# Splitting VectorE's weight subtraction into four column parts (recommendation model, one core)

## The chip, the cores and the metric

The kernel runs on one NeuronCore of a Trainium2 chip. The metric is device time in microseconds, the median of several executions, lower is better. Engines are called as the profile calls them: PE (TensorE matmul), PEld (its weight loads), DVE (VectorE), ACT (ScalarE), POOL (GpSimd), SP (the engine that issues the plain DMAs).

## The reference

A DLRM forward pass for a batch of 512 samples, all in float32:

```
x = relu chain of 13(16) -> 512 -> 256 -> 128        # bottom MLP
emb = 26 rows of 128 per sample, gathered from 26 tables of 12500 rows
feats = [x, emb]                                      # 27 vectors of 128
pair  = feats . feats^T, upper triangle               # 351 numbers per sample
y = [x, pair, 0] -> 1024 -> 1024 -> 512 -> 256 -> 1   # top MLP, relu between
```

## The kernel before

**Tiles.** The batch is four tiles of 128 samples, and each tile two halves of 64 (eight halves, k = 0 to 7).

**Gathers.** POOL issues 104 indirect DMAs (line 308), 13 per half. Each fetches 128 rows of 128 floats into a slot of a ring of 31 slots (`rows`), by 128 row numbers that it reads from a column of `row_index` in SBUF. Gather c waits until the transposes of gather c - 31 are done, and otherwise POOL issues one after the other.

**Banks.** The 13 gathers of a half form four banks of 4, 3, 4 and 2 gathers; bank u is bank u mod 4 of half u div 4. PE waits for the whole bank to land and transposes its gathers into PSUM (`turned`, line 377). ACT (lines 500, 501) and DVE (lines 612 to 616) copy even and odd banks into `feats`. Two banks make a chunk: 8 steps of the pair products on PE (line 391, `dots_ps`), which ACT and DVE copy to `dot`. DVE and ACT then place the pairs (line 637 is a masked copy) and split them into a high and a low part.

**Top layers.** The first three top layers are computed with operands split in two: a high part that is the value cast to the fp32r format, and a low part that is the value minus the high part. Three of the four products of parts are taken (line 434). Weights of these layers are 30 pieces of 128x512, in 15 units of two pieces; with the unit for the bottom output's rows there are 16 units. SP loads the raw weights in six transfers. For each unit ACT casts `w_raw` to `w_hi` (line 489), and DVE subtracts: `w_lo = w_raw - w_hi` (line 590), one instruction over 128 partitions and 1024 columns, both inputs in SBUF. PE waits for a unit with the semaphore `w_lo_ready` the first time that it uses it, in the first batch tile.

**Order.** The order of work on PE, ACT and DVE is written out by hand, step by step. On DVE units 0 to 15 stand between copies of banks and chunks, placements and drains of accumulators, for example `unit(8); unit(9); turn(0, 1); unit(10); unit(11)`; some of them directly behind one another. DVE takes its steps strictly in that order. On PE the banks stand between the pieces of the top layers; a bank that has not landed holds all that comes behind it. The last step per batch tile is a 256-wide layer (line 409) and a dot product on DVE (lines 683 to 688), after which SP writes 128 results (line 293).

Of the kernel before, what the change touches and what calls it, by code (L numbers as in the profile page):

```python
# [7 lines left out]
F32 = mybir.dt.float32  # L8
# [3 lines left out]
ALU = mybir.AluOpType  # L12
# [48 lines left out]
WIDE = 512  # L61
# [15 lines left out]
UNIT = 2  # L77
UNITS = 1 + SPLIT // UNIT
TRANSFERS = [1, 3, 2, 2, 4, 4]
TRANSFER_AT = [sum(TRANSFERS[:d]) for d in range(len(TRANSFERS) + 1)]  # L80

LATE_PIECES = 10
# [46 lines left out]
def dlrm(nc, cat, dense, emb, bottom_w, top_w, top_w3, constants, bias0, rest, out):  # L129
# [20 lines left out]
    with ctx:  # L150
        def sb(name, shape, dt=F32):
            return ctx.enter_context(nc.sbuf_tensor(name, shape, dt))

        def sem(name):
            return ctx.enter_context(nc.semaphore(name))
# [29 lines left out]
        w_lo = sb("w_lo", [P, SPLIT, WIDE], F32R)  # L185
# [33 lines left out]
        bottom_loaded = [sem(f"bottom{n}_loaded") for n in range(2)]  # L219
        weights_loaded = [sem(f"weights{d}_loaded") for d in range(len(TRANSFERS))]  # L220
        w3_loaded = sem("w3_loaded")
# [4 lines left out]
        w_hi_ready, w_lo_ready = sem("w_hi_ready"), sem("w_lo_ready")  # L226
# [28 lines left out]
        def flat(x):  # L255
            return x.rearrange("p a c -> p (a c)")

        def high(p, n):

            late = p - (SPLIT - LATE_PIECES)  # L260
            return w_hi_early[:, p:p + n, :] if late < 0 else w_hi_late[:, late:late + n, :]

        def unit_high(u):
            return flat(wb_hi[:, :, :] if u == 0 else high((u - 1) * UNIT, UNIT))

        def unit_at(bottoms, tops, u):
            return flat(bottoms[:, :, :] if u == 0 else tops[:, (u - 1) * UNIT:u * UNIT, :])
# [7 lines left out]
        def _(sp):  # L275
# [6 lines left out]
            width = UNIT * WIDE  # L282
            for d, n in enumerate(TRANSFERS):
                u = TRANSFER_AT[d]
                to = flat(wb_raw[:, :, :] if d == 0 else w_raw[:, (u - 1) * UNIT:(u - 1 + n) * UNIT, :])
# [184 lines left out]
        def _(act):  # L470
# [12 lines left out]
            def unit(u):  # L483
                act.wait_ge(weights_loaded[max(d for d in range(len(TRANSFERS)) if TRANSFER_AT[d] <= u)], 16)
                if (u - 1) * UNIT >= SPLIT - LATE_PIECES:

                    act.wait_ge(group_done, N_BOTTOM)
                    act.wait_ge(act_taken, N_BOTTOM)
                nc.scalar.copy(unit_high(u), unit_at(wb_raw, w_raw, u)).then_inc(w_hi_ready, 1)
# [74 lines left out]
        def _(dve):  # L564
# [22 lines left out]

            def unit(u):
                dve.wait_ge(w_hi_ready, u + 1)
                nc.vector.tensor_tensor(unit_at(wb_lo, w_lo, u), unit_at(wb_raw, w_raw, u), unit_high(u).bitcast(F32), ALU.subtract)\  # L590
                  .then_inc(w_lo_ready, 1)

            def first(k):
                return nc.vector.tensor_copy(feats[:, k % 2, :, :, 0].rearrange("d i s -> d s i"),
# [104 lines left out]

            indices()  # L700
            bank(1); unit(0); first_half(); unit(1); unit(2); bank(3)
            split_bottom(); unit(3); bottom_part(0, 0); chunk(0); chunk(1); bottom_part(0, 1)
            bottom_part(1, 0); unit(4); bank(5); place(0); bottom_part(1, 1); bottom_part(2, 0)
            bank(7); bottom_part(2, 1); bottom_part(3, 0); chunk(2); split(0); chunk(3)
            unit(5); bank(9); place(1); bottom_part(3, 1); split(1); unit(6)
# [144 lines left out]
```

## Time and profile before

| | |
|---|---|
| median of 3 runs | 201.77 us (201.45 to 202.61) |
| the profiled execution's own time | 201.98 us |
| its span (first to last instruction) | 200.2 us |
| PE busy | 172.6 us, 86% of the span |
| POOL busy | 106.7 us, 53% |
| DVE busy | 95.9 us, 48% |
| ACT busy | 77.5 us, 39% |
| DVE subtractions of line 590 | 16 of 1.2 us each, between 21.5 and 82.2 us |

The profile is of one execution. The difference between its own time and the span, 1.8 us, lies around the first and last instruction. Times in the rows are microseconds from the span's start, and means are nanoseconds.

### The profile page before, as it was taken

The page shows a single profiled execution, that of the slowest core. Times are in us where ns is not written, and L with a number is a line of the kernel's source. Part 1 is how long each engine was busy: PE and PEld are TensorE (multiplying, and loading weights), DVE is VectorE, ACT ScalarE, POOL GpSimd, SP SyncE. Part 2 cuts the span into 40 slices and gives each one's busy share as a digit, 9 for nine tenths or more (in the row PEclk, how much of TensorE's full clock was granted, in tenths as well). Part 3 has the DMA queues.
Part 4 walks back from the last instruction along what each step waited for, and adds up shares of the span by engine and source line. Part 5 has one row for each costly group of instructions (what it writes and reads, how often), then busy time and mean ns, then how long its engine had stood idle before and what let it go on. Part 6 is the DMA issues. An engine that isn't in the chain of part 4 may idle for free.

```text
span 200.2 us, 2532 instructions
## 1 busy us (share of the span) xinstructions
PE 172.6 (86%) x908; PEld 140.3 (70%) x908; DVE 95.9 (48%) x197; ACT 77.5 (39%) x150; POOL 106.7 (53%) x108
## 2 busy tenths in 40 slices
PE   3999688494999999599999699999989999999910
PEld 1334387393888788498898479889868888889800
DVE  1000668836868897455372544737270853313220
ACT  1435939145347936253163125423362412111100
POOL 2777877877787877777777777777200000000000
PEclk9999969979589999889999999999999999999996
DMA  4999999511112112121226222221100000000000
GB/s 110 336 401 401 413 406 393 158 46 48 52 45 57 38 39 52 49 53 52 50 57 46 16 93 52 57 55 51 34 5 0 0 2 0 3 0 0 0 0 0
DMA packets 5708, 18.37 MB, mean 92 GB/s; under 512 B 2464, under 2 KB 2720, under 8 KB 4928
## 3 DMA queue, kind: packets, MB, share of 16 engines
q1 hardware_dynamic: 2368, 11.39, 15.0%
q0 software_dynamic: 3328, 6.82, 13.8%
q8 instruction: 7, 0.11, 0.3%
q14 instruction: 5, 0.04, 0.1%
HBM read 18.21 MB, written 0.00 MB: 91 GB/s over the span
## 4 chain that ended last, share of the span: by engine, by line
PE 41%; POOL 32%; DMA 12%; issue 10%; DVE 1%
POOL rows L308 32%; PE acc L434 25%; DMA rows<-emb,row_index 11%; PE dots_ps L391 8%; PE turned L443 4%; PE acc L409 3%; PE turned L377 2%; DMA cat_i<-cat 1%; DVE vectors L685 0%; DVE vectors L683 0%; DVE drained L676 0%; DVE logits L688 0%; DVE row_f L569 0%; DVE row_index L572 0%; DVE wrap L567 0%
## 5 line engine op out<-in xcount | busy, mean ns | idle before, releaser
L308 POOL DMA_INDIRECT rows<-emb,row_index x104 | 106.5, 1024 | 34.9 <-issue 27.7
L434 PE MATMUL acc<-w_lo,xt_hi 128*128 128x512 f32 (+1 forms) x104 | 38.5, 375 | 0.0
L391 PEld LDWEIGHTS dots_ps<-feats 128*128 128x128 f32 x256 | 36.2, 223 | 1.1 <-issue 0.5
L391 PE MATMUL dots_ps<-feats 128*128 128x108 f32 x256 | 36.6, 305 | 0.0
L377 PE MATMUL turned<-consts,rows 128*128 128x128 f32 x104 | 18.3, 296 | 14.7 <-DMA rows<-emb,row_index 14.7
L500 ACT COPY feats<-turned 128x512 f32<-128x512 f32 x16 | 17.1, 1068 | 33.8 <-PE turned L377 33.7
L612 DVE COPY feats<-turned 128x256 f32<-128x256 f32 x16 | 9.9, 620 | 41.2 <-PE turned L377 41.2
L377 PEld LDWEIGHTS turned<-consts,rows 128*128 128x128 f32 x104 | 13.2, 152 | 20.9 <-DMA rows<-emb,row_index 18.8
L434 PE MATMUL acc<-w_hi,xt_hi 128*128 128x512 f32 x56 | 23.1, 413 | 0.0
L542 ACT ACTIVATE xt_hi<-turned 128x512 fp32r<-128x512 f32 x16 | 9.6, 599 | 34.1 <-PE turned L443 34.1
L434 PEld LDWEIGHTS acc<-w_lo,xt_hi 128*128 128x128 f32 x104 | 19.6, 189 | 3.1
L434 PE MATMUL acc<-w_hi_late,xt_hi 128*128 128x512 f32 (+1 forms) x48 | 17.0, 366 | 0.0
L695 DVE SCALAR_TENSOR_TENSOR xt_lo<-turned,xt_hi 128x512 fp32r<-128x512 f32 x16 | 10.8, 688 | 11.3 <-ACT xt_hi L542 11.0
L434 PE MATMUL acc<-w_hi,xt_lo 128*128 128x512 f32 x56 | 15.9, 400 | 0.0
L637 DVE COPY_PREDICATED pairs<-consts,dot 32x192 f32<-32x192 uint32 x40 | 14.8, 369 | 1.7 <-ACT pairs L521 0.8
L627 DVE COPY dot<-dots_ps 32x216 f32<-32x216 f32 x32 | 12.1, 380 | 7.0 <-PE dots_ps L391 6.4
L676 DVE TENSOR_TENSOR drained<-acc,vectors 128x512 f32<-128x512 f32 (+1 forms) x13 | 8.4, 648 | 14.1 <-PE acc L434 14.0
L509 ACT COPY dot<-dots_ps 32x216 f32<-32x216 f32 x32 | 10.6, 332 | 9.7 <-PE dots_ps L391 9.4
L443 PE MATMUL turned<-consts,drained 128*128 128x128 f32 x80 | 12.2, 278 | 0.3 <-DVE drained L676 0.3
L590 DVE TENSOR_TENSOR w_lo<-w_raw,w_hi 128x1024 fp32r<-128x1024 f32 x10 | 11.9, 1213 | 0.0
L434 PEld LDWEIGHTS acc<-w_hi,xt_hi 128*128 128x128 f32 x56 | 10.5, 188 | 1.9
L434 PE MATMUL acc<-w_hi_late,xt_lo 128*128 128x512 f32 (+1 forms) x48 | 11.7, 359 | 0.0
(55 smaller groups left out, 212.7 us busy)
## 6 DMA issues: line engine op xcount, KB each, us to landing
w_raw<-top_w SPq DMA_DIRECT2D x2, 2048.0 KB, 23.7
w_raw<-top_w SPq DMA_DIRECT2D x2, 1024.0 KB, 13.6
rows<-emb,row_index POOLq DMA_INDIRECT x104, 2.7
w_raw<-top_w SPq DMA_DIRECT2D x1, 1536.0 KB, 11.1
vectors<-rest SPq DMA_DIRECT2D x1, 1024.5 KB, 28.3
w_bottom<-bottom_w SPq DMA_DIRECT2D x1, 640.0 KB, 4.2
wb_raw<-top_w SPq DMA_DIRECT2D x1, 512.0 KB, 5.7
bias_all<-bias SPq DMA_DIRECT2D x1, 512.0 KB, 7.0
```

What stands on the lines that cost most here:

```text
L308: pool.indirect_dma_start(rows[:, c % ROW_RING, :], None, emb, bass.IndirectOffsetOnAxis(ap=row_index[:, c:c + 1], axis=0),).then_inc(gath ...
L377: tr = pe.transpose(turned[:, n % 2, g, :], rows[:, c % ROW_RING, :], ident[:, :])
L391: mm = pe.matmul(dots_ps[:, n % 2, x, 0:GROUP * NF], feats[:, k % 2, i, :, :].rearrange("p s f -> p (s f)"), feats[:, k % 2, i, :, 0:NF], ...
L434: op = pe.matmul(acc[:, n % 2, 0:width_of(b, g)], x, w, start=i == 0, stop=i == len(steps) - 1)
L443: tr = pe.transpose(turned[:, n % 2, m, :], drained[:, (b * 5 + g) % 2, m * P:(m + 1) * P], ident[:, :])
L500: nc.scalar.copy(to[:, FIRST_AT:NF, :, :], source)
L509: op = nc.scalar.copy(dot[0:QUAD, :, s, c * CHUNK:(c + 1) * CHUNK], dots_ps[QUAD * s:QUAD * s + QUAD, n % 2, :, s * NF:(s + 1) * NF].rearr ...
L590: nc.vector.tensor_tensor(unit_at(wb_lo, w_lo, u), unit_at(wb_raw, w_raw, u), unit_high(u).bitcast(F32), ALU.subtract)\
L612: op = nc.vector.tensor_copy(part_of(k, j // 2)[:, THEN_AT:THEN_AT + THEN_TABLES, :, :], bank_rows(n, 2))
L627: op = nc.vector.tensor_copy(dot[0:QUAD, :, s, c * CHUNK:(c + 1) * CHUNK], dots_ps[QUAD * s:QUAD * s + QUAD, n % 2, :, s * NF:(s + 1) * NF ...
L637: return nc.vector.copy_predicated(pairs[QUAD * q:QUAD * q + QUAD, :, :], mask[0:QUAD, m:m + KT].unsqueeze(2).to_broadcast([QUAD, KT, HALF ...
L695: nc.vector.scalar_tensor_tensor(out=xt_lo[layer][:, m, :].rearrange("p m i -> p (m i)"), in0=turned[:, n % 2, :, :].rearrange("p m i -> p ...
```

## The change

The subtraction of a unit is issued as four instructions of 256 columns each, over the same 1024 columns in order. Only the last of the four increments `w_lo_ready`, and only the first waits for `w_hi_ready`. Nothing else changes.

```diff
+UNIT_PARTS = 4
...
             def unit(u):
                 dve.wait_ge(w_hi_ready, u + 1)
-                nc.vector.tensor_tensor(unit_at(wb_lo, w_lo, u), unit_at(wb_raw, w_raw, u), unit_high(u).bitcast(F32), ALU.subtract)\
-                  .then_inc(w_lo_ready, 1)
+
+                lo, raw, hi = unit_at(wb_lo, w_lo, u), unit_at(wb_raw, w_raw, u), unit_high(u).bitcast(F32)
+                for q in range(UNIT_PARTS):
+                    at = slice(q * UNIT * WIDE // UNIT_PARTS, (q + 1) * UNIT * WIDE // UNIT_PARTS)
+                    op = nc.vector.tensor_tensor(lo[:, at], raw[:, at], hi[:, at], ALU.subtract)
+                op.then_inc(w_lo_ready, 1)
```

## Rows read from the trace of the kernel before

**Rows 1.** The page's busy times by engine, and the granted clock in 40 slices.
```profile
PE 172.6 (86%) x908; PEld 140.3 (70%) x908; DVE 95.9 (48%) x197; ACT 77.5 (39%) x150; POOL 106.7 (53%) x108
PEclk9999969979589999889999999999999999999996
```
**Rows 2.** The page's chain that ended last: shares of the span by line.
```profile
POOL rows L308 32%; PE acc L434 25%; DMA rows<-emb,row_index 11%; PE dots_ps L391 8%; PE turned L443 4%; PE acc L409 3%; PE turned L377 2%; DMA cat_i<-cat 1%; DVE vectors L685 0%; DVE vectors L683 0%; DVE drained L676 0%; DVE logits L688 0%; DVE row_f L569 0%; DVE row_index L572 0%; DVE wrap L567 0%
```
**Rows 3.** Waits of the whole span: waiter, what ended it, total, times, longest.
```profile
PE turned L377 <- DMA rows<-emb,row_index: 14.7, 10, 2.8
```
**Rows 4.** POOL's groups of 21.5-50.9, 50.9-83.3 and 83.3-142 us: count, busy, mean ns.
```profile
L308 POOL DMA_INDIRECT rows<-emb,row_index x21 | 23.0, 1094 | 6.4 <-issue 6.4
...
L308 POOL DMA_INDIRECT rows<-emb,row_index x22 | 25.7, 1168 | 6.7 <-issue 6.1 <-PE turned L377 0.6
...
L308 POOL DMA_INDIRECT rows<-emb,row_index x47 | 44.5, 946 | 14.3 <-issue 11.3 <-PE turned L443 1.8 <-PE turned L377 1.2
```
**Rows 5.** POOL in order of time: start, duration, instruction, idle before it.
```profile
21.54 1.98 POOL L308 DMA_INDIRECT rows<-emb,row_index  x1 [0.30 <-issue]
23.83 1.76 POOL L308 DMA_INDIRECT rows<-emb,row_index  x1 [0.30 <-issue]
...
64.51 2.42 POOL L308 DMA_INDIRECT rows<-emb,row_index  x1 [0.30 <-issue]
...
80.30 0.94 POOL L308 DMA_INDIRECT rows<-emb,row_index  x1 [0.30 <-issue]
81.55 1.47 POOL L308 DMA_INDIRECT rows<-emb,row_index  x1 [0.30 <-issue]
```
**Rows 6.** DVE in order of time; x2 is two instructions with their common duration.
```profile
21.50 1.22 DVE L590 TENSOR_TENSOR wb_lo<-wb_raw,wb_hi 128x1024 fp32r<-128x1024 f32 x1
...
23.55 2.36 DVE L590 TENSOR_TENSOR w_lo<-w_raw,w_hi 128x1024 fp32r<-128x1024 f32 x2
...
54.52 0.35 DVE L657 TENSOR_TENSOR pairs_lo<-pairs,pairs_hi 128x192 fp32r<-128x192 f32 x1
54.79 2.36 DVE L590 TENSOR_TENSOR w_lo<-w_raw,w_hi 128x1024 fp32r<-128x1024 f32 x2
...
63.77 2.34 DVE L590 TENSOR_TENSOR w_lo<-w_raw,w_hi 128x1024 fp32r<-128x1024 f32 x2
```
**Rows 7.** DVE's groups of the whole span, by form: count, busy, mean ns.
```profile
L590 DVE TENSOR_TENSOR w_lo<-w_raw,w_hi 128x1024 fp32r<-128x1024 f32 x10 | 11.9, 1213 | 0.0
...
L676 DVE TENSOR_TENSOR drained<-acc,vectors 128x256 f32<-128x256 f32 x2 | 0.9, 426 | 2.6 <-PE acc L434 2.6
```
**Rows 8.** DVE's waits between 50.9 and 83.3 us.
```profile
DVE feats L612 <- PE turned L377: 4.8, 3, 2.3
DVE drained L676 <- PE acc L434: 2.1, 2, 1.3
```
**Rows 9.** PE in order of time: transposes of banks, and chunks of pair products.
```profile
49.81 0.90 PE L377 MATMUL turned<-consts,rows 128*128 128x128 f32 x3 [2.79 <-DMA rows<-emb,row_index]
...
68.88 0.55 PE L377 MATMUL turned<-consts,rows 128*128 128x128 f32 x3 [0.44 <-DMA rows<-emb,row_index]
...
82.89 0.66 PE L377 MATMUL turned<-consts,rows 128*128 128x128 f32 x4 [2.33 <-DMA rows<-emb,row_index]
...
84.09 3.30 PE L391 MATMUL dots_ps<-feats 128*128 128x108 f32 x16
...
91.27 1.93 PE L391 MATMUL dots_ps<-feats 128*128 128x108 f32 x16
...
93.03 0.60 PE L377 MATMUL turned<-consts,rows 128*128 128x128 f32 x4
...
113.63 0.66 PE L377 MATMUL turned<-consts,rows 128*128 128x128 f32 x4 [1.78 <-DMA rows<-emb,row_index]
```
**Rows 10.** POOL in order of time: last gather of bank 18.
```profile
89.56 0.94 POOL L308 DMA_INDIRECT rows<-emb,row_index  x1 [0.30 <-issue]
```
**Rows 11.** PE and SP in order of time: last bank of gathers, writes of results.
```profile
148.61 0.44 PE L377 MATMUL turned<-consts,rows 128*128 128x128 f32 x2 [0.94 <-DMA rows<-emb,row_index]
...
105.04 87.81 SPq L293 DMA_DIRECT2D out<-logits  x4
```

## The prediction

> **What bounds the kernel now.** I read the busy shares first: PE is at 86%, DVE at 48%, and the granted clock dips in the slices around 30 us, 50 to 60 us and 80 to 85 us and is full later [rows 1]. So PE is nearly the bound, but it has pauses. The chain that ended last says of what: POOL's gathers are 32% of the span, PE's products 25%, the gathers' transfers 11%; the subtraction of line 590 is not in it at all [rows 2]. The waits agree: PE sat idle for 14.7 us, ten times, for gathered rows, and for hardly anything else [rows 3]. So ahead of about 83 us the kernel runs at the rate at which POOL issues gathers, and after it mostly at PE's own rate.
>
> Then POOL. It issues without pause: the idle time ahead of each gather is 0.30 us, a fixed share of the issue. In 83.3-142 us a gather takes 946 ns in the mean of 47, but 1094 ns in 21.5-50.9 us (21) and 1168 ns in 50.9-83.3 us (22) [rows 4]. Over 944 ns that is 21 x 0.150 + 22 x 0.224 = 3.15 + 4.93 = 8.1 us of delay, all in the stretch in which DVE makes the low parts. Single rows show the partner. The gather at 21.54 took 1.98 us, and the subtraction started at 21.50 [rows 5, 6]. Its end less 0.94 is 22.58, which is the subtraction's start plus 1.08; its duration is 1.22. The gather at 81.55 ends the list in the same way (0.53 over). Ten gathers are so delayed by line 590, together 7.5 us (1.04, 0.82, 0.57, 0.28, 1.02, 1.48, 0.60, 0.52, 0.63, 0.53); the remaining 0.6 are with other DVE instructions of two SBUF inputs. A gather that starts while such an instruction reads waits until 1.08 us of it are gone, and then takes its 0.94. A subtraction that starts behind a gather's start does it no harm.
>
> What happens between two instructions decides this case. The gather at 23.83 fell into the first of two adjacent subtractions (start 23.55, pair 2.36, so the second started at 23.55 + 2.36 - 1.21 = 24.70). It ended at 25.59, so it got in at 24.65, ahead of the second [rows 5 to 7]. The one at 64.51 ended at 66.93 and got in at 65.99, behind the second (63.77 + 2.34): it lost that turn. Of the six gathers with another such instruction right behind the one they met, five got in between and one did not.
>
> **The change part by part.** It removes 16 instructions of 1024 columns and adds 64 of 256.
>
> DVE's own cost. Two adjacent subtractions start 1.15 us apart (2.36 - 1.21), and a 192-column one is followed after 0.27 us (54.52 to 54.79) [rows 6, 7]. That is 1.06 ns a column, and 0.34 us for 256. Four make 1.35 us against 1.15 or 1.13, so +0.20 to +0.22 a unit; to the end it is 3 x 0.34 + 0.43 (the 256-column drain, rows 7) = 1.45 against 1.21. The most is 16 x 0.22 = 3.5 us. The least is nothing, if the fixed part shrinks between instructions that have no wait between them, which no row shows for this kind. I take 3.5. Ten units lie in 50.9-83.3, +2.2 us there; DVE idles 4.8 + 2.1 = 6.9 us in that stretch, waiting for PE [rows 8]. If PE comes 2.7 us earlier within it (from 1.5 to 4.2, below), 4.2 remain for 2.2. What is queued behind a unit (a copy of a bank, a drain, a low part of x) is late by at most 0.44 us in a run of two units before DVE next idles. So DVE's cost is hidden; without that cover it would be 2.2 us.
>
> POOL's gain. A gather now meets an instruction that holds it for some 0.27 us. Starts are about 1.3 us apart, and the units last 16 x 1.35 = 21.6 us, so some 16 gathers start in them. In a part a gather waits 0.14 us in the mean; with five in six getting in at each boundary, another 0.34 / 5 = 0.07; it is in a reading part 85% of the time: 0.18 x 16 = 2.9 us. POOL gains 7.5 - 2.9 = 4.6 us by 83 us. The bounds: nothing lost in a collision, +7.5 us; no admission within a unit, and the ten delays grow by 0.22 each and by some two more of 0.75, -3.7 us.
>
> What PE makes of it. Its start of the bank at 49.81 was late by 2.79 [rows 9]. Its last gather was issued after three of the ten collisions (1.04 + 0.82 + 0.57 = 2.4 us); the five units by then cost 5 x 0.18 = 0.9 in my account, so it lands 1.5 us earlier. At 68.88 PE waited only 0.44 and the rows are some 3.3 earlier: PE is 1.5 + 0.44 = 1.9 early. At 82.89 it waited 2.33; PE could be 4.3 early, the rows (issued at 80.30, rows 5) are 7.0 - 2.8 = 4.2 early. The pause nearly goes: 4.2. With it goes the slow clock behind it: the chunk at 84.09 took 3.30 us, at full clock it takes 1.93 (91.27), 1.4 us; the transposes beside it 0.4 [rows 9]. The clock had been full until the pause. So PE would be 6.0 early at 87. There the gathers hold it again: the last one of bank 18 was issued at 89.56 to 90.50 and with the 1.7 us after which the one of 80.30-81.24 landed it is there at 92.2; the transposes started at 93.03, 0.8 later [rows 5, 9, 10]. PE can be at most 4.6 + 0.8 = 5.4 early, and is.
>
> After that I find no further change. PE is late next at 113.63 (1.78) and 148.61 (0.94). Both follow a write of results (the first at 105.04), behind which gathers land some 5 us later than else [rows 9, 11]. The writes come when PE is done with a tile, so they move with PE, and the pauses stay. From 149 us on there are no gathers.
>
> The sum: 201.98 - 5.4 = 196.6 us for the profiled execution; it is 0.2 over the median of 201.77, so the median would be 196.4. I say 196.5.
>
> On the lock a rule of the Trainium skill says something else. SBUF — State Buffer, section "Who interferes with whom", holds that `tensor_tensor` did not stall DMAs issued by POOL, since it takes only the pair's read interface and the writing of descriptors needs the other (the page calls this inferred). By that rule the change brings POOL nothing, only the DVE cost, which is rival (c) below: 202 us. The trace differs: 1.98 us and 2.42 us instead of 0.94 [rows 5].
>
> **The rivals.** (a) *POOL never gets in within a unit.* The five admissions were at boundaries where DVE also had a semaphore to look at; the parts have none. Then the lock is held 1.35 us instead of 1.13 and gathers wait longer: about +2.5 us (between +2.2 and +3.7). PE's pauses at 49.81 and 82.89 grow with it, and nothing hides it, since POOL's issue is the chain: 201.98 + 2.4 = 204.4 us. It decides if fewer than about one boundary in three within a unit lets POOL in. For it: the loss at 64.51. Against it: five to one, and the two kinds of boundary show the same fixed gap of 0.06 us. (b) *Half of the gain.* POOL gains 2.5 us; the pause at 82.89 keeps 1.8 of its 2.33 us and with it the slow clock: 201.98 - 2.5 = 199.5. (c) *The change does nothing for POOL*, the collisions being another thing than I read: DVE's cost is hidden, 202 us. Against it stand ten of ten coincidences. (d) *An admitted gather keeps DVE out for its whole 0.94 us.* Sixteen admissions would add up to 15 us to DVE, 9 of them in 50.9-83.3 against 6.9 idle. DVE becomes the bound there, with 2.2 of its own cost: 201.98 + 9 + 2.2 - 6.9 = 206.3. Against it: the gather admitted at 24.65 did not hold the subtraction at 24.70, the pair lasted 2.36 us as did the pair at 54.79, between which none got in [rows 5, 6].
>
> The same page of the Trainium skill, section "Who interferes with whom", states (d) as the rule: whoever is first has the shared pair for the whole instruction, and the other is fully blocked. The trace agrees for DVE holding POOL and not for the reverse.
>
> **How the numbers follow.** Forecast 60%, 196.5 us, its own range 194.5 (7.5 us of POOL's delay gone, less what DVE takes back) to 198.5. (b) 13%, 199.5. (c) 7%, 202. (a) 17%, 204.4. (d) 3%, 206. The range over all: 194.3 to 203.0, which leaves out most of (a), all of (d) and a few per cent at the low end. Under 0.5% (1.0 us) a measurement of this kernel would not tell from no change. Faster: 60 + 13, less a rest of 1 = 72%; within: 7 + 2 = 9%; slower: 19%.
>
> **What would show it.** Right: DVE has 64 instructions of some 420 ns; POOL's mean in 50.9-83.3 falls from 1168 to about 1020 ns, no gather over 1.5 us; the last gather is issued at about 136 instead of 140.85; PE's wait at 82.89 is under 0.5 us and the chunk behind it takes 1.93. Wrong by (a): gathers of 1.5 to 2.5 us still, and a longer pause at 83. Wrong by (d): parts of line 590 with some 0.9 us between them. Wrong in the last step: POOL gains its 4.6 us but PE's pauses at 113 and 148 grow by as much.

## The result: faster by 1.2%, less than half of what was forecast

| | before | after |
|---|---|---|
| median, runs on the same chip | 201.96 us | 200.09 us (15 runs) |
| ratio, 95% interval | | 0.988 (0.9845 to 0.9916) |
| the profiled execution, its span | 201.98, 200.2 | 199.51, 197.7 |
| last gather issued at | 140.85 us | 138.42 us |
| DVE busy | 95.9 us | 99.1 us |

Some executions of most versions come out over 1.5% above its fastest; the medians include them, the ratios and their intervals leave them out.

196.5 us were forecast, 5.4 us below the execution profiled before; measured are 2.5 us between the profiled executions and 1.9 between the medians. The time lies in the stated range, near rival (b), with the sign of the forecast.

The page of the changed kernel, busy shares and granted clock (to compare with [rows 1]), and the chain by line [rows 2]:
```profile
PE 171.2 (87%) x908; PEld 138.6 (70%) x908; DVE 99.1 (50%) x245; ACT 77.7 (39%) x150; POOL 104.2 (53%) x108
PEclk9999969969699999999999799999999999999995
POOL rows L309 29%; PE acc L435 28%; DMA rows<-emb,row_index 11%; PE dots_ps L392 6%; PE turned L444 4%; PE acc L410 3%; PE turned L378 3%; DMA cat_i<-cat 1%; DVE vectors L690 0%; DVE vectors L688 0%; DVE drained L681 0%; DVE logits L693 0%; DVE row_f L570 0%; DVE row_index L573 0%; DVE wrap L568 0%
```
POOL's share of the chain fell from 32 to 29%, PE's products rose to 28%. The slow clock in the slices of 80 to 90 us is gone; a new dip stands at 109 to 114 us.

The gathers of the same three stretches [rows 4], grouped by line (count, busy, mean ns):
```profile
L309 POOL DMA_INDIRECT rows<-emb,row_index x23 | 23.2, 1010 | 7.0 <-issue 7.0
...
L309 POOL DMA_INDIRECT rows<-emb,row_index x24 | 26.2, 1091 | 7.3 <-issue 7.0 <-PE turned L444 0.3
...
L309 POOL DMA_INDIRECT rows<-emb,row_index x45 | 43.3, 961 | 13.7 <-issue 11.0 <-PE turned L378 2.1 <-PE turned L444 0.6
```
The mean fell from 1094 to 1010 and from 1168 to 1091 ns. The second figure was to be 1020. POOL in order of time (compare [rows 5]) shows why:
```profile
45.77 0.99 POOL L309 DMA_INDIRECT rows<-emb,row_index  x1 [0.30 <-issue]
47.07 1.84 POOL L309 DMA_INDIRECT rows<-emb,row_index  x1 [0.30 <-issue]
...
53.15 1.03 POOL L309 DMA_INDIRECT rows<-emb,row_index  x1 [0.30 <-issue]
54.48 1.03 POOL L309 DMA_INDIRECT rows<-emb,row_index  x1 [0.30 <-issue]
...
62.07 2.85 POOL L309 DMA_INDIRECT rows<-emb,row_index  x1 [0.30 <-issue]
65.22 1.07 POOL L309 DMA_INDIRECT rows<-emb,row_index  x1 [0.30 <-issue]
```
and DVE over the same time [rows 6]:
```profile
45.97 0.77 DVE L632 COPY dot<-dots_ps 32x216 f32<-32x216 f32 x2
46.68 1.41 DVE L595 TENSOR_TENSOR w_lo<-w_raw,w_hi 128x256 fp32r<-128x256 f32 x4
...
52.67 0.35 DVE L662 TENSOR_TENSOR pairs_lo<-pairs,pairs_hi 128x192 fp32r<-128x192 f32 x1
52.94 2.77 DVE L595 TENSOR_TENSOR w_lo<-w_raw,w_hi 128x256 fp32r<-128x256 f32 x8
...
60.64 0.77 DVE L632 COPY dot<-dots_ps 32x216 f32<-32x216 f32 x2
61.34 2.75 DVE L595 TENSOR_TENSOR w_lo<-w_raw,w_hi 128x256 fp32r<-128x256 f32 x8
64.12 0.69 DVE L700 SCALAR_TENSOR_TENSOR xt_lo<-turned,xt_hi 128x512 fp32r<-128x512 f32 x1
```
The gathers at 53.15 and 54.48 start inside units 6 and 7 and lose 0.09 us each: they get in at the end of the part that they met. The one at 47.07 got in at 47.07 + 1.84 - 0.94 = 47.97, which is the end of the reading of unit 5 (46.68 + 1.29); the one at 62.07 at 63.98, the end of units 8 and 9 together (61.34 + 2.64). These two started in the second part of four and in the third part of eight, and were held through two and five boundaries.

PE [rows 9]:
```profile
47.58 0.55 PE L378 MATMUL turned<-consts,rows 128*128 128x128 f32 x3 [1.23 <-DMA rows<-emb,row_index]
...
66.84 0.55 PE L378 MATMUL turned<-consts,rows 128*128 128x128 f32 x3 [0.79 <-DMA rows<-emb,row_index]
...
79.83 0.66 PE L378 MATMUL turned<-consts,rows 128*128 128x128 f32 x4 [1.32 <-DMA rows<-emb,row_index]
...
80.76 1.93 PE L392 MATMUL dots_ps<-feats 128*128 128x108 f32 x16
...
84.28 0.55 PE L378 MATMUL turned<-consts,rows 128*128 128x128 f32 x3 [0.65 <-DMA rows<-emb,row_index]
...
87.40 1.93 PE L392 MATMUL dots_ps<-feats 128*128 128x108 f32 x16
...
109.84 0.66 PE L378 MATMUL turned<-consts,rows 128*128 128x128 f32 x4 [1.85 <-DMA rows<-emb,row_index]
...
115.34 1.93 PE L392 MATMUL dots_ps<-feats 128*128 128x108 f32 x16
...
146.25 0.44 PE L378 MATMUL turned<-consts,rows 128*128 128x128 f32 x2 [1.44 <-DMA rows<-emb,row_index]
```
The chunk after the pause at 80 us runs at full clock. PE is ahead of the kernel before by 2.2 us at 47.6, 2.0 at 66.8, 3.1 at 79.8, 3.9 at 87.4, 3.8 at 109.8, then 2.9 at 115.3 (118.20 there) and 2.4 at 146.3.

### The profile page after: what moved, and what is told of

It is laid out like the page before. It is cut to its first block, busy times and chain, and to the rows that moved or that the text cites. A ratio compares the mean times of both kernels' runs of the same rounds, so it can differ in the third digit from the quotient of the medians.

```text
span 197.7 us, 2580 instructions
## 1 busy us (share of the span) xinstructions
PE 171.2 (87%) x908; PEld 138.6 (70%) x908; DVE 99.1 (50%) x245; ACT 77.7 (39%) x150; POOL 104.2 (53%) x108
## 4 chain that ended last, share of the span: by engine, by line
PE 44%; POOL 29%; DMA 12%; issue 10%; DVE 1%
POOL rows L309 29%; PE acc L435 28%; DMA rows<-emb,row_index 11%; PE dots_ps L392 6%; PE turned L444 4%; PE acc L410 3%; PE turned L378 3%; DMA cat_i<-cat 1%; DVE vectors L690 0%; DVE vectors L688 0%; DVE drained L681 0%; DVE logits L693 0%; DVE row_f L570 0%; DVE row_index L573 0%; DVE wrap L568 0%
## 5 line engine op out<-in xcount | busy, mean ns | idle before, releaser
L309 POOL DMA_INDIRECT rows<-emb,row_index x104 | 104.0, 1000 | 34.9 <-issue 28.3
L435 PE MATMUL acc<-w_lo,xt_hi 128*128 128x512 f32 (+1 forms) x104 | 39.1, 381 | 0.0
L392 PE MATMUL dots_ps<-feats 128*128 128x108 f32 x256 | 35.3, 298 | 0.4 <-issue 0.4
L392 PEld LDWEIGHTS dots_ps<-feats 128*128 128x128 f32 x256 | 34.6, 214 | 1.4 <-issue 0.9
L378 PE MATMUL turned<-consts,rows 128*128 128x128 f32 x104 | 17.6, 286 | 13.0 <-DMA rows<-emb,row_index 13.0
L378 PEld LDWEIGHTS turned<-consts,rows 128*128 128x128 f32 x104 | 12.6, 146 | 19.6 <-DMA rows<-emb,row_index 17.3
L435 PE MATMUL acc<-w_hi_late,xt_hi 128*128 128x512 f32 (+1 forms) x48 | 17.5, 375 | 0.0
L595 DVE TENSOR_TENSOR w_lo<-w_raw,w_hi 128x256 fp32r<-128x256 f32 x40 | 13.9, 415 | 0.0
```

The source lines that it names most:

```text
L309: pool.indirect_dma_start(rows[:, c % ROW_RING, :], None, emb, bass.IndirectOffsetOnAxis(ap=row_index[:, c:c + 1], axis=0),).then_inc(gath ...
L378: tr = pe.transpose(turned[:, n % 2, g, :], rows[:, c % ROW_RING, :], ident[:, :])
L392: mm = pe.matmul(dots_ps[:, n % 2, x, 0:GROUP * NF], feats[:, k % 2, i, :, :].rearrange("p s f -> p (s f)"), feats[:, k % 2, i, :, 0:NF], ...
L435: op = pe.matmul(acc[:, n % 2, 0:width_of(b, g)], x, w, start=i == 0, stop=i == len(steps) - 1)
L595: op = nc.vector.tensor_tensor(lo[:, at], raw[:, at], hi[:, at], ALU.subtract)
```

## The experiments

Every timed run is given as its ratio to the kernel before on the same chip, with a 95% interval. "Held" means that a gather which started in a unit got in only at the end of the run of adjacent units. It is read by arithmetic as above: start of the gather plus what it took over 0.94 us, less the start of the run, is then 1.29 us for one unit and 2.64 us for two. The "excess ahead of 84 us" of a profile is what all gathers that start before 84 us take over 0.94 us each, added up.

**e1: the changed kernel again**, no edit.

> The changed kernel once more. In its first profile two gathers were held through every boundary of their units (1.84 and 2.85 us), both in units that stand directly behind a chunk copy (units 5, and 8 with 9); all others took at most 1.31 us. Theory A (what precedes the unit decides): a gather that starts in units 5, 8 or 9 is held to their end again, none elsewhere. Theory B (each boundary is a draw): the long gathers lie in other units this time, or there is none. Time about 0.988 of before.

Measured: 198.41 us, 0.9857 (0.9808 to 0.9906). Gathers in unit 5 (2.13 us), units 8 and 9 (3.09 us) and unit 15 (1.86 us) were held, all others in units took at most 1.14 us. Unit 15 stands behind a chunk copy and one short SBUF subtraction; in the first profile its gather (1.31 us) had been held to the end as well. Theory A stands, the independent draw (B) does not.

**e2: one SBUF copy between.**
```diff
+            def between():
+                nc.vector.tensor_copy(row_f[:, 0:1], wrap[:, 0:1])
-            ... chunk(3); unit(5) ...   chunk(5); unit(8); unit(9)
+            ... chunk(3); between(); unit(5) ...   chunk(5); between(); unit(8); unit(9)
```

> One DVE copy of a single column (128 partitions) between the chunk copies and unit 5, and between the chunk copies and unit 8. Theory A, in the form that the instruction directly in front decides: no gather over 1.4 us, POOL's last gather some 2.5 us earlier than in the changed kernel (about 136), time 198 us or less. Theory A', that the state outlasts one instruction, and theory B: gathers of 1.8 to 2.9 us as before, time 199.5 to 200.

Measured: 200.04 us, 0.9899 (0.9857 to 0.994); units 5 (1.88 us) and 8, 9 (3.10 us) still hold. It is not the instruction directly in front. One run that had never held before did so: units 13 and 14, 3.13 us. So holds also occur elsewhere, rarely.

**e3: a copy across partitions, out of SBUF.**
```diff
+            def across(i):
+                nc.vector.tensor_copy(row_f[0:QUAD, i:i + 1], wrap[3 * QUAD:, i:i + 1])
...
+            across(0); unit(6) ...  across(1); unit(10) ...  across(2); unit(13)
```

> A copy of one column from partitions 96-127 to 0-31 of SBUF is put directly ahead of units 6, 10 and 13, of which none held a gather for long. Theory A, if the chunk copies act by their change of partitions: gathers that start in units 6 and 7, 10 and 11, 13 and 14 now take 1.5 to 2.9 us, the last gather is issued at 141 or later. Theory B, or if the chunk copies act by something else (their PSUM input): gathers there stay at 1.0 to 1.1 us.

Measured (one execution): 200.93 us. Units 6, 7, 10, 11, 13 and 14 let their gathers in (at most 0.13 us lost); 5, 8, 9 and 15 held. A 32-partition copy out of SBUF does not do it.

**e4: one SBUF input; the low parts of the weights are left out.**
```diff
-                for q in range(UNIT_PARTS): ... tensor_tensor(lo[:, at], raw[:, at], hi[:, at], ALU.subtract)
+                op = nc.vector.tensor_scalar(unit_at(wb_lo, w_lo, u), unit_at(wb_raw, w_raw, u), 0.0, 0.0, ALU.mult, ALU.add)
```

> The low parts of the weights are left out (zeros are written): one instruction of 1024 columns per unit with one SBUF input, by tensor_scalar. If it runs at one column a cycle (1.2 us) and gathers are held only by two inputs: no gather in it is longer than 0.95 us, POOL gains the whole 7.5 us over the kernel before, and the time is the ceiling of what the change can bring: 194 to 196 us. If PE is not held by gathers then, its pauses at 49, 68 and 82 us are gone. If it runs at two columns a cycle (0.65 us) it may hold gathers too; then by less than half as much.

Measured: 196.78 us, 0.976 (0.97 to 0.9821). The grouped row gives its duration:
```profile
L592 DVE TENSOR_SCALAR w_lo<-w_raw 128x1024 fp32r<-128x1024 f32 x15 | 10.0, 689 | 0.2 <-ACT w_hi_late L490 0.2
```
One instruction takes 0.69 us, against 1.21 for the subtraction, and it still holds gathers: the nine that started in one lost 0.06 to 0.50 us each, 1.9 in all. The excess ahead of 84 us is 4.05 us (8.37 before, 5.16 in the changed kernel). So it is not the ceiling that it was meant to be, but it halves both the DVE work and the excess and gains 2.4%.

**e5: other quarters of the chunk.**
```diff
-                for s in range(2, GROUP):      # DVE
+                for s in (1, 0):
-                for s in range(2):             # ACT
+                for s in (2, 3):
```

> In all profiles so far the gathers that were held through every boundary began in units 5, 8, 9 and 15 (once 13), and for 5, 8, 9 and 15 the last DVE instruction that read PSUM is a chunk copy that starts at partition 96. One column's copy in between changed nothing. Here DVE copies the chunk's quarters 1 and 0, in this order, and ACT the quarters 2 and 3. Theory A2 (the partition at which the last PSUM read started decides): no gather over 1.4 us in any unit, POOL's last gather at about 136, 198 us or less. Theory C (the chunk copies act by something else, such as letting the queue of DVE run full, since each of them still takes 0.39 us): the gathers in units 5, 8, 9 and 15 are held as before.

Measured: 200.43 us, 0.9928 (0.9876 to 0.998); units 5, 8, 9 and 15 held, so the partition at which the last PSUM read starts does not decide (A2 falls). Two more were held, unit 3 (1.82 us) and units 10, 11. For these, DVE and POOL in order of time:
```profile
61.81 2.75 DVE L595 TENSOR_TENSOR w_lo<-w_raw,w_hi 128x256 fp32r<-128x256 f32 x8
64.49 0.67 DVE L700 SCALAR_TENSOR_TENSOR xt_lo<-turned,xt_hi 128x512 fp32r<-128x512 f32 x1
65.09 1.41 DVE L595 TENSOR_TENSOR w_lo<-w_raw,w_hi 128x256 fp32r<-128x256 f32 x4
```
```profile
62.66 2.72 POOL L309 DMA_INDIRECT rows<-emb,row_index  x1 [0.30 <-issue]
65.68 2.98 POOL L309 DMA_INDIRECT rows<-emb,row_index  x1 [0.30 <-issue]
```
Here the 128-partition instruction at 64.49 started 0.07 us ahead of the end of the run in front (61.81 + 2.75 = 64.56). In the changed kernel it started behind that end (64.12 against 64.09), and unit 10 let its gather in. That this overlap is the cause isn't shown.

**e6: a copy of 32 partitions out of PSUM, in front of units that never held.**
```diff
+                if (b, g) == (3, 1):           # bottom_part, ahead of units 6, 7
+                    op = nc.vector.tensor_copy(row_f[0:QUAD, 8:9], acc[3 * QUAD:, n % 2, 0:1])
...
+                if (b, g) == (0, 1):           # turn, ahead of units 10, 11
+                    op = nc.vector.tensor_copy(row_f[0:QUAD, 9:10], turned[3 * QUAD:, n % 2, 0, 0:1])
```

> The reverse: a copy of one PSUM column from partitions 96-127 to SBUF partitions 0-31 behind the drain of part 3.1 (ahead of units 6, 7) and behind turn(0, 1) (ahead of units 10, 11). No gather was held in these units in any of six profiles. Theory A2: gathers in units 6, 7, 10 and 11 now take 1.5 to 3 us. Theory C: they stay at 1.0 to 1.1 us. In both the gathers in units 5, 8 and 9 are held.

Measured (one execution): 203.18 us. DVE in order of time, and POOL:
```profile
54.18 0.16 DVE L588 COPY row_f<-acc 32x1 f32<-32x1 f32 x1
54.27 0.34 DVE L664 TENSOR_TENSOR pairs_lo<-pairs,pairs_hi 128x192 fp32r<-128x192 f32 x1
54.54 2.75 DVE L597 TENSOR_TENSOR w_lo<-w_raw,w_hi 128x256 fp32r<-128x256 f32 x8
```
```profile
54.56 3.56 POOL L309 DMA_INDIRECT rows<-emb,row_index  x1 [0.30 <-issue]
```
Behind one 0.16 us copy of one column, units 6 and 7 held a gather for 2.62 us; units 10 and 11 held one for 2.33 us. The last gather was issued at 143.47.

**e7: DVE's order changed.**
```diff
-            unit(5); bank(9) ...        chunk(5); unit(8); unit(9); turn(0, 1) ...
+            bank(9); unit(5) ...        chunk(5); turn(0, 1); unit(8); unit(9) ...
-            take(0, 3); chunk(6); split(2); unit(15)
+            take(0, 3); unit(15); chunk(6); split(2)
```

> DVE's order: unit 5 behind bank 9 and not behind chunk 3, units 8 and 9 behind turn(0, 1) and not behind chunk 5, unit 15 ahead of chunk 6 and not behind it. Theories A2 and C both: no gather over 1.4 us, POOL's last gather at 136 to 136.5, PE's bank at 80 us some 1.5 us earlier, time 0.98 of before. Theory B (a draw at each boundary): long gathers appear in some other unit, time as the changed kernel.

Measured: 197.05 us, 0.9813 (0.9728 to 0.9898). Units 5, 8, 9 and 15 let their gathers in; one gather, in unit 12, was held (1.64 us), against the expectation that none would take over 1.4. The excess ahead of 84 us is 2.84 us, and the last gather is issued at 135.27, somewhat earlier than the 136 expected. The interval overlaps that of the changed kernel, so the gain of the order on top of the parts rests on the profile more than on the time. PE's pause at 77.5 us shrinks to 0.43:
```profile
77.52 0.66 PE L378 MATMUL turned<-consts,rows 128*128 128x128 f32 x4 [0.43 <-DMA rows<-emb,row_index]
```

**e8: eight parts.**
```diff
-UNIT_PARTS = 4
+UNIT_PARTS = 8
```

> Eight parts of 128 columns. If the gathers that get in wait for the end of one part only: they take 0.98 to 1.03 us and not 1.0 to 1.13, 0.8 us less over all; those in units 5, 8, 9 and 15 are held through eight parts, each longer by 0.27 us. DVE spends another 16 x 4 x 0.07 = 4.5 us, 2.7 in the stretch from 50 to 83 us, where it idles about 4. Sum: 0 to +1 us against four parts.

Measured: 204.7 us (200.28 to 208.94), 1.003 (0.9964 to 1.0096); the medians are further apart than that, 204.7 against 201.74. It was to cost 1 us against four parts at most. In units that let a gather in it loses 0.10 us at most, often nothing. But units 11, 12, 13 and 14, which mostly let them in with four parts, held too, and units 8, 9 and 15 as before:
```profile
67.34 2.32 POOL L309 DMA_INDIRECT rows<-emb,row_index  x1 [0.30 <-issue]
...
69.97 1.91 POOL L309 DMA_INDIRECT rows<-emb,row_index  x1 [0.30 <-issue]
72.18 3.69 POOL L309 DMA_INDIRECT rows<-emb,row_index  x1 [0.30 <-issue]
```
The excess ahead of 84 us is 9.72 us, more than before the change. With parts this short a run isn't all or nothing: units 10 and 11 let one gather in (0.08 us lost) and held the next (1.38), and the gather in unit 5 got in ahead of the last part of eight, after 0.94 us.

**e9: the order of e7 with undivided subtractions.** The edit is that of e7, on the kernel before.

> The kernel before, with the order of e7 (units 5, 8, 9 and 15 away from the chunk copies) and undivided subtractions. Theory 1 (the order only keeps parts from being run together): a gather still waits for 1024 columns, ten times 0.3 to 1.0 us; only the double hold in units 8 and 9 (1.48 us) can go; time 0.995 to 1.0 of before. Theory 2 (the order by itself is the better one, whatever the parts): time 0.985 to 0.99, as far below the kernel before as e7 lies below the changed kernel.

Measured: 199.85 us, 0.9928 (0.9887 to 0.997), between the two theories. In its profile POOL has 7.36 us of excess ahead of 84 us (8.37 before). Order alone gives 0.7%, parts alone 1.2% (1.4% in e1), both 1.9%; neighbours among these intervals overlap.

**e10: DVE's added cost alone.**
```diff
-                for q in range(UNIT_PARTS):
-                    at = slice(q * UNIT * WIDE // UNIT_PARTS, (q + 1) * UNIT * WIDE // UNIT_PARTS)
+                for q in range(1):
+                    at = slice(0, UNIT * WIDE)
                     op = nc.vector.tensor_tensor(lo[:, at], raw[:, at], hi[:, at], ALU.subtract)
+                for q in range(UNIT_PARTS - 1):
+                    op = nc.vector.tensor_tensor(row_f[:, 3 * u + q:3 * u + q + 1], wrap[:, q:q + 1], wrap[:, q + 8:q + 9], ALU.subtract)
```

> DVE's added cost without the boundaries: each unit is the undivided subtraction and behind it three subtractions of one column, whose results nobody uses. DVE busy rises by about as much as in the changed kernel, some 3 us of pitch. If that cost is hidden, as predicted: PE waits for nothing new and the time is that of before (within 0.5%). If DVE's cost is what ate the missing 3 us: +1.5 to +3 us. A gather may now get in behind each undivided subtraction, so the hold over units 8 and 9 may go.

Measured: 200.23 us, 0.9899 (0.9822 to 0.9975). DVE is busy for 99.3 us, as in the changed kernel, and nothing is lost by it: the cost is hidden. That it is faster than before was not expected. POOL did not gain (last gather 141.13), and PE waited for the same bank at about the same time, but the clock stayed full behind the pause:
```profile
83.23 0.66 PE L378 MATMUL turned<-consts,rows 128*128 128x128 f32 x4 [2.66 <-DMA rows<-emb,row_index]
84.16 1.93 PE L392 MATMUL dots_ps<-feats 128*128 128x108 f32 x16
```
The chunk took 1.93 us, and 3.30 in the kernel before [rows 9]: 1.4 of the 1.6 us between the two profiled executions. Whether its other executions were faster for the same reason isn't shown. By time alone, e10 (0.9899) can't be told from the changed kernel (0.988). What tells the two apart is POOL: its last gather is issued 2.7 us earlier in the changed kernel.

One gather here met unit 8 directly behind the chunk copies and still got in at 64.75 + 1.53 - 0.94 = 65.34, the end of unit 8's reading and ahead of unit 9:
```profile
64.26 1.20 DVE L595 TENSOR_TENSOR w_lo<-w_raw,w_hi 128x1024 fp32r<-128x1024 f32 x1
65.39 0.28 DVE L597 TENSOR_TENSOR row_f<-wrap 128x1 f32<-128x1 f32 x3
65.60 1.21 DVE L595 TENSOR_TENSOR w_lo<-w_raw,w_hi 128x1024 fp32r<-128x1024 f32 x1
```
```profile
64.75 1.53 POOL L309 DMA_INDIRECT rows<-emb,row_index  x1 [0.30 <-issue]
```

**e11: results written later.**
```diff
-                sp.wait_ge(last_step, 3 * (b + 1))
+                sp.wait_ge(last_step, 3 * max(b + 1, TILES - 1))
```

> The changed kernel, but SP writes the results of tiles 0 and 1 only together with those of tile 2. If these writes hold the gathers behind them, as predicted: the gathers at 103 us and at the end land 2.6 to 2.9 us after their issue and not 6.7 to 8, PE's pauses at 110 us (1.85) and 146 us (1.44) go, and with them the slow clock behind the first: 2.5 to 4 us faster than the changed kernel, some 196. Otherwise no change.

Measured: 196.1 us, 0.9713 (0.9637 to 0.9788), 1.7% below the changed kernel's ratio. Of the windows of the changed kernel (PE, PEld, DVE, ACT, POOL busy, clock, DMA share, GB/s):
```profile
103.00:108.00 5.00, 4.99 (x24) 3.78 (x22) 2.48 (x8) 0.31 (x1) 3.91 (x4) 1.00 0.49 40
108.00:113.00 5.00, 3.16 (x12) 2.60 (x13) 1.10 (x3) 1.50 (x3) 3.85 (x4) 0.79 0.31 66
113.00:118.00 5.00, 5.00 (x34) 4.45 (x33) 2.27 (x4) 1.22 (x3) 3.82 (x4) 0.87 0.20 53
```
and of the same windows with late writes:
```profile
103.00:108.00 5.00, 5.00 (x25) 4.12 (x24) 2.16 (x8) 0.59 (x2) 3.90 (x4) 1.00 0.19 54
108.00:113.00 5.00, 5.00 (x33) 4.29 (x32) 3.17 (x7) 2.15 (x4) 3.88 (x4) 1.00 0.19 52
113.00:118.00 5.00, 5.00 (x40) 4.75 (x39) 2.75 (x6) 1.64 (x4) 3.78 (x4) 1.00 0.20 52
```
POOL's excess and its last gather (138.43) are those of the changed kernel; PE has no pause at 110 and 146 us. One pause of 1.06 us remains at 125.7. In the changed kernel the gathers issued from 101.8 to 105.6 us landed 5.7 to 6.4 us after their issue had ended, and the last one 6.8; here it is 1.6 to 2.0 and 1.7. The two early writes of 128 results of 4 bytes cost this kernel some 3 us.

**e12: four parts, the order of e7 and the late writes.**

> Four parts, the order of e7 and the late writes together. If the three gains are apart from each other: 197.05 less about 2.5, some 194.5 us, 0.967 to 0.97 of before. If PE is its own bound once the gathers are early, less: 196.

Measured: 193.3 us, 0.9553 (0.9477 to 0.963), the fastest version here, though in its profile units 12 and 13, 14 held gathers and the pause at 79.85 was 2.63 us.

**f1 and f2: what makes a run hold.** As e6, with the added copies over all partitions of PSUM (f1), or over partitions 0 to 31 (f2).
```diff
-                    op = nc.vector.tensor_copy(row_f[0:QUAD, 8:9], acc[3 * QUAD:, n % 2, 0:1])
+                    op = nc.vector.tensor_copy(row_f[:, 8:9], acc[:, n % 2, 0:1])            # f1
+                    op = nc.vector.tensor_copy(row_f[0:QUAD, 8:9], acc[0:QUAD, n % 2, 0:1])  # f2
```

> As e6, but the added copies ahead of units 6, 7 and 10, 11 read one PSUM column over all 128 partitions, as the instruction in front of them does. Theory P (a copy of 32 partitions out of PSUM makes the following run impenetrable): gathers in units 6, 7, 10 and 11 take 1.0 to 1.1 us again. Theory Q (any added short instruction that leaves DVE's sequence without a gap does it): they take 1.3 to 3.6 us as in e6.

> As e6, but the added copies read partitions 0 to 31 of PSUM, so that they neither change the starting partition nor are held for it. Theory P: gathers in units 6, 7, 10 and 11 are held as in e6. A third theory R (the change of the starting partition does it): 1.0 to 1.1 us. Theory Q: held.

Measured (one execution each): f1 197.9 us, f2 207.32 us. The gathers of f1 in units 6 and 7, and of f2 (the first started in the short subtraction in front of the run at 54.45 and got in at its end):
```profile
52.66 1.10 POOL L309 DMA_INDIRECT rows<-emb,row_index  x1 [0.30 <-issue]
54.06 1.04 POOL L309 DMA_INDIRECT rows<-emb,row_index  x1 [0.30 <-PE turned L378]
```
```profile
54.20 3.82 POOL L309 DMA_INDIRECT rows<-emb,row_index  x1 [0.30 <-issue]
...
67.06 3.21 POOL L309 DMA_INDIRECT rows<-emb,row_index  x1 [0.30 <-issue]
70.58 3.15 POOL L309 DMA_INDIRECT rows<-emb,row_index  x1 [0.30 <-issue]
```
In f1 the units behind the added copy let gathers in (1.15 us at most), in f2 both runs behind it held (3.82 and, units 10 and 11, 3.15 us); units 3, 12 and 13, 14 held too, without one in front. So f2 by itself says little: in the other ten profiles with four parts such runs held six times together, in f2 alone three times. Theory P (a copy of 32 partitions out of PSUM ahead of the run, whatever its partitions, makes it hold; one of 128 partitions, or one of 32 out of SBUF, does not) agrees with e3, with units 5, 8 and 9 of e5, and with e6, f1 and f2, where the edit and its control are single executions. It isn't the whole rule: units 10 and 11 of e5 held without such a copy directly ahead, and behind such copies a gather got in between units 8 and 9 in e10 and ahead of unit 5's last part in e8.

**f3: two parts.**
```diff
-UNIT_PARTS = 4
+UNIT_PARTS = 2
```

> Two parts of 512 columns in the order of the changed kernel. A gather that gets in waits 0.27 us in the mean and not 0.13; the runs behind chunk copies are held whole, 0.2 us shorter than with four parts. DVE spends 0.07 us a unit, not 0.21. POOL: some 16 x 0.13 = 2 us worse than four parts, 1 us better from the shorter holds: 0.99 to 0.995 of before.

Measured: 197.54 us, 0.9849 (0.9798 to 0.99), better than the 0.99 to 0.995 expected and not to be told from four parts (0.988 and 0.9857); its excess ahead of 84 us is 4.62 us, and units 5 and 8, 9 held.

## Why the prediction was wrong in size and right in kind

Between the profiled executions 5.4 us were forecast and 2.5 came. Of the 2.9 missing, 1.5 were lost by 87 us, at POOL; 0.9 at 111 us, by the clock; and 0.5 at 146 us, at the last pause. Two steps failed: the draw at each boundary, and "After that I find no further change".

**Right: what bounds, and the lock.** POOL's issue is the path up to about 83 us, and DVE's two-input subtractions lengthen it. Of the 15 gathers that waited in a unit of the changed kernel's profile, 12 waited 1.27 us in all, 0.11 each. Rival (a), that no boundary inside a unit lets POOL in, is false, and so is (d): the eight parts of units 6 and 7, with two gathers let in, last 2.77 us. Rival (c) falls with the same rows, and with e6, where DVE held a gather for 2.62 us. Against these rows stands the sentence of the Trainium skill that the prediction set beside it (SBUF — State Buffer, "Who interferes with whom": `tensor_tensor` did not stall POOL's DMAs, with an inferred reason); but the prediction took it for the whole of that section, which also says that a DVE instruction with two SBUF inputs contends with a GpSimd instruction that reads SBUF, as these gathers do for their row numbers.

**Wrong: "another 0.34 / 5", the draw at each boundary.** This is the first step that failed. I took five wins in six as a chance that holds for every boundary apart, and 2.9 us for all units. Measured are 4.45 us, of which 3.18 are three held gathers (0.90, 1.91, 0.37). With parts of 256 columns, holding went with the whole run: in the eight profiles with four parts in the old order (the changed kernel, e1, e2, e3, e5, e6, e11, f1), and in f2, units 5 and 8, 9 were held 18 times of 18; with the order of e7, in two profiles, never. The one loss of the kernel before, at 64.51 [rows 5], was in just these units, behind chunk copies; one row of DVE's order ahead of it would have shown the difference to the five wins. POOL's gathers around 83 us start 3.1 us earlier, not 4.6, and its last one 2.43: 7.5 - 4.45 = 3.05 from the units, less 0.6 of new waits behind other DVE instructions after 84 us (mean 961 instead of 946 ns).

**Right, with the smaller gain put in: PE's limit at 87 us.** "POOL's gain + 0.8" gives 3.05 + 0.8 = 3.9, measured are 91.27 - 87.40 = 3.9.

**Half right: "With it goes the slow clock behind it".** The clock was full behind the pause at 80 us, as forecast, but the 1.8 us put down to it are not shown to be the change's. In 16 profiles PE waited for this bank's gathers. In nine of them it did so for 0.43 to 1.42 us, and the chunk behind ran at full clock. In six it did so for 2.3 to 3.0 us: the chunk ran at full clock three times (2.66 in e10, 2.68 in e5, 2.99 in e2) and slow three times (2.33 before, 2.63 in e12, 3.00 in e9). In e8 the pause was 1.06 us, but the clock had been slow since another of 2.96 us at 79. So here no short pause by itself was followed by the slow clock, and long ones were or weren't. That the kernel before would have had the slow clock here in each execution was assumed from one profile.

**Wrong: "After that I find no further change".** This is the second step that failed. In the changed kernel the clock fell at about 111 us, behind a pause of 1.85 us, where the kernel before kept it full behind 1.78. This cost about 0.9 us (3.8 early at 109.8, 2.9 at 115.3). e1, the same kernel, has pauses of 0.80 and 0.41 us there and a full clock from 109 to 118, and its chunk starts at 114.28 instead of 115.34: the 0.9 us belong to one execution, and how often it happens stays open.

**Half right: "the pauses stay".** Pauses at 110 and 146 us follow PE; e11 shows that they come from the writes. But the last grew from 0.94 to 1.44, since PE had gained 2.9 and POOL 2.4.

**Right: DVE's cost is hidden.** Busy time rose by 3.2 us (3.5 forecast), 60 of the 64 parts have means of 415 and 416 ns, e10 shows no loss by as much.

**The sum by measured terms**, between profiled executions: 3.9 at 87 us, -0.9 for the clock at 111, -0.5 for the last pause: 2.5.

**Open.** Why a 32-partition copy out of PSUM should have this effect, why it failed to in e10 and in unit 5 of e8, and what made the rarer holds without one (units 13, 14 in e2, e12, f2; unit 12 in e7, e12, f2; unit 3 in e5, f2; units 10, 11 in e5; units 11 to 14 in e8). e3, e6, f1 and f2 are one execution each. And as e10's profile shows, some 0.7% of one execution's time in this kernel can be the clock. So the time alone doesn't show how much of the 1.2% is the parts'; that they free POOL is shown by the excess (3.2 us less) and by its earlier gathers.

## What to carry to other kernels

Where POOL's indirect gathers are the path, look at the duration of each gather beside DVE's two-input instructions in SBUF: every long one is time that more but shorter instructions, or another order of DVE, may give back; two parts gave as much here as four within the intervals, and eight gave nothing. A chance taken from a handful of events holds only if they are alike: before using "five in six", look at what stands in front of the one. And ask of every small DMA what lands late beside it: two early writes of 128 results cost more here than the change had brought.

## What the runs showed of the hardware that was not expected

- A DVE copy of 32 partitions by one column out of PSUM (0.16 us) ahead of eight adjacent two-input subtractions was followed by POOL being kept out for the whole run (2.62 us); behind the same copy over 128 partitions it was not (0.16 us lost). Each is one execution.
- `tensor_scalar` of 1024 float32 columns from SBUF to SBUF took 0.69 us against 1.21 for the subtraction, and still held gathers (up to 0.50 us).
- Gathers issued around a write of 128 x 4 bytes landed 4 to 5 us late (5.7 to 6.8 us after their issue and not 1.6 to 2.0); without it the pauses were gone.
- The granted clock fell or stayed behind pauses of the same length (slow at 2.33, 2.63 and 3.00 us, full at 2.66, 2.68 and 2.99 us).
